# Attention kernel: projections two row blocks at a time, offsets of the first units spread by TensorE, values summed by VectorE

### What does this kernel compute?

```python
q = (x @ Wq).reshape(b, t, h, dh).transpose(0, 2, 1, 3)
k = (x @ Wk).reshape(b, t, h, dh).transpose(0, 2, 1, 3)
gl_v = (x @ Ws).reshape(b, t, h, e)
wv = _topk_mask(gl_v, SEL) * jax.nn.sigmoid(gl_v)
xv = jnp.einsum('btd,edk->btek', x, Wv)
v = jnp.einsum('bthe,btek->bhtk', wv, xv)
scores = jnp.einsum('bhid,bhjd->bhij', q * scale, k)
probs = jax.nn.softmax(scores, axis=-1)
attn = jnp.einsum('bhij,bhjd->bihd', probs, v)
mask_o = _topk_mask((x @ Wd).reshape(b, t, h, e), SEL)
out = jnp.einsum('bthe,bthk,ekd->btd', mask_o, attn, Wo)
```

### What does the change do?

1. Two row blocks are turned in the same step (j = 8, in the last two units also j = 0), each into one bank, and both are projected two steps later into one bank each half. 24 blocks are done inside the loop and 8 behind it. In the loop a turn has four transposes instead of three, over columns that overlap, and one ScalarE copy instead of two.
2. All steps from the third on are seeded by ScalarE; the `pick` matmuls are gone. For the first two steps and for units 1 and 2 the offsets are spread by TensorE (`spread_shift`) into PSUM; ScalarE copies them to SBUF for later steps. Later units use the DMA as before.
3. The values have the experts innermost. GpSimd only weighs them (two multiplications per two row blocks, two buffers); VectorE sums the five experts in one reduction (`add_values`).

```diff
 def turned_in(g):
     u, j = divmod(g, UNIT)
-    if UNIT + 1 <= u < UNIT + 9 and j in (8, 10):
-        return 2 * (u - UNIT - 1) + (j == 10)
-    if u in (NU - 2, NU - 1) and j in (0, 8, 10):
-        return JT + 3 * (u - NU + 2) + (0, 8, 10).index(j)
-    return None
+    n = None
+    if UNIT + 1 <= u < UNIT + 9 and j == 8:
+        n = u - UNIT - 1
+    if u in (NU - 2, NU - 1) and j in (0, 8):
+        n = JT // 2 + 2 * (u - NU + 2) + j // 8
+    return [] if n is None else [2 * n, 2 * n + 1]
...
+def values_added_in(g):
+    u, j = divmod(g, UNIT)
+    if g < 2 * (JT // 2 - 2):
+        return [g // 2 + 2]
+    if j == (2 if u else 12) and u < NU - NCH:
+        return [(u // NCH + 1) * (JT // 2) + 2 * (u % NCH)]
+    if j == 0 and 0 < u <= NU - NCH:
+        return [((u - 1) // NCH + 1) * (JT // 2) + 2 * ((u - 1) % NCH) + 1]
+    return []
...
-IN_TAIL = JT + 6
+IN_TAIL = JT + 8
+BY_TENSOR = 3
...
+    if _j == 12 and _u + 1 < BY_TENSOR:
+        _what += [("shift", _u + 1)] * 2
...
-def seeded(g):
-    n, second = divmod(g, BLOCK)
-    return n > 0 and not (second and any(what in ("turned", "projected") for what, _ in BESIDE[g - 1 - BLOCK]))
...
 # GpSimd
-                def values(t, part):
...
+                def weigh_values(t, j):
                     p, n = divmod(t, JT // 2)
+                    if j == 0:
                         pool.wait_ge(xv_in[t % 3], 16 * (t // 3 + 1))
+                        if t >= 2:
+                            pool.wait_ge(v_ready, t - 1)
+                    e.tensor_tensor(mixed_v[t % 2][:, j], xv_c[t % 3][:, j].unsqueeze(1).to_broadcast([P, 2, DH, E]),
+                                    gates[:, p // PAIRS * JT + 2 * n + j, p % PAIRS * 2:p % PAIRS * 2 + 2, :]
+                                    .unsqueeze(2).to_broadcast([P, 2, DH, E]), ALU.mult).then_inc(v_mixed, 1)
...
 # VectorE
+                def add_values(t):
+                    p, n = divmod(t, JT // 2)
+                    eng.wait_ge(v_mixed, 2 * (t + 1))
+                    if p >= 2:
+                        eng.wait_ge(av_step, PAIR * (p - 1))
+                    v.tensor_reduce(v_sb[p % 2][:, 2 * n:2 * n + 2].rearrange("p j h d -> p (j h) d"),
+                                    mixed_v[t % 2][:].rearrange("p j h d e -> p (j h) d e"), AX.X, ALU.add
+                                    ).then_inc(v_ready, 1)
...
 # TensorE
+                def spread_shift(u, banks):
+                    pe.wait_ge(shift_ready, u + 1)
                     for h in range(2):
                         for i in range(4):
+                            ins = mm(banks[:, h, i * P:(i + 1) * P], shift[:, u % 2, h, i:i + 1].to_broadcast([P, P]),
+                                     ident_r[:], start=(i == 0), stop=True, skip_group_check=True)
+                    return ins
...
-                def shifts(g):
...
-                        mm(s_ps[2 * pair_of(g) + h], pick[HALVES[h], :], shift_t[u % 2][HALVES[h], h, :],
-                           start=True, stop=False)
...
-                    for k in range(3):
-                        w = P if k < 2 else DH
-                        ins = nc.tensor.transpose(bank[0:w, k * P:(k + 1) * P], a[:, k * P:k * P + w], ident[:])
+                    for k, at in enumerate((0, P, XV - P, XV - P)):
+                        if k < 3 or not tail_rows(f):
+                            ins = mm(bank[:, k * P:(k + 1) * P], a[:, at:at + P], ident[:], start=(k == 0), stop=True,
+                                     is_transpose=True, skip_group_check=True)
...
 # ScalarE
-                    a(acc_t[f % 2][:, 0:2, :], bank[:, 0:2 * P].rearrange("p (c n) -> p c n", c=2), ACT.Copy)
-                    a(acc_t[f % 2][0:DH, 2, :], bank[0:DH, 2 * P:3 * P], ACT.Copy).then_inc(turned_out, 1)
+                    a(acc_t[f % 2][:], bank[:, 0:3 * P].rearrange("p (c n) -> p c n", c=3), ACT.Copy).then_inc(turned_out, 1)
```

More of the change, by code:

```diff
@@ L488 @@
 BLOCK = 2
-CONSTS = 7
+CONSTS = 2
 PBUF = 6
@@ L521, in turned_in @@
     u, j = divmod(g, UNIT)
-    if UNIT + 1 <= u < UNIT + 9 and j in (8, 10):
-        return 2 * (u - UNIT - 1) + (j == 10)
-    if u in (NU - 2, NU - 1) and j in (0, 8, 10):
-        return JT + 3 * (u - NU + 2) + (0, 8, 10).index(j)
-    return None
-def projected_in(g):
[L531 to L534, removed]
+    n = None
[4 more added lines that the diff above has]
+    return [] if n is None else [2 * n, 2 * n + 1]
+def projected_in(g):
+    return turned_in(g - BLOCK) if g >= BLOCK else []
+def values_added_in(g):
[7 more added lines that the diff above has]
+    return []
 PROJECTIONS = {}
@@ L552 @@
         _what.append(("sums", _u - 1))
-    if projected_in(_g) is not None:
-        _what.append(("projected", projected_in(_g)))
+    if projected_in(_g):
+        _what.append(("projected", projected_in(_g)[0]))
     if _u and _j == 6:
         _what += [("columns", _u - 1), ("rows", _u - 1)]
-    if turned_in(_g) is not None:
-        _what.append(("turned", turned_in(_g)))
+    if _j == 12 and _u + 1 < BY_TENSOR:
+        _what += [("shift", _u + 1)] * 2
+    _what += [("turned", f) for f in turned_in(_g)]
     BESIDE[_g] = _what
@@ L565, in pair_of @@
     return (n + second) % 2
-def seeded(g):
-    n, second = divmod(g, BLOCK)
-    return n > 0 and not (second and any(what in ("turned", "projected") for what, _ in BESIDE[g - 1 - BLOCK]))
 def seeds(g):
-    return sum(seeded(x) for x in range(g + 1))
+    return g - 1
 def summed(g):
@@ L604, in attend @@
         ones = sb("ones", [P, DH])
-        pick = sb("pick", [P, P], F32R)
         tops = sb("tops", [P, 2, 4, NCH, 2])
@@ L617, in attend @@
         v_sb = [sb(f"v_sb{n}", [P, JT, 2, DH]) for n in range(2)]
-        xv_c = [sb(f"xv_c{n}", [P, 2, E, DH]) for n in range(3)]
-        mixed_v = sb("mixed_v", [P, 2, 2, E, DH])
+        xv_c = [sb(f"xv_c{n}", [P, 2, DH, E]) for n in range(3)]
+        mixed_v = [sb(f"mixed_v{n}", [P, 2, 2, DH, E]) for n in range(2)]
         mixed_o = sb("mixed_o", [P, 2, 2, E, DH])
@@ L636, in attend @@
         mx_full, mx_free = sem("mx_full"), sem("mx_free")
-        shift_ready, shift_turned, shift_0_in, seed_in = sem("shift_ready"), sem("shift_turned"), sem("shift_0_in"), sem("seed_in")
+        shift_ready, shift_turned, shift_copied, seed_in = [sem(n) for n in ("shift_ready", "shift_turned", "shift_copied", "seed_in")]
         shift_out, shift_in = sem("shift_out"), sem("shift_in")
@@ L644, in attend @@
         ident_copied = sem("ident_copied")
-        xv_in, v_link, v_ready = [sem(f"xv_in{n}") for n in range(3)], sem("v_link"), sem("v_ready")
+        xv_in, v_mixed, v_ready = [sem(f"xv_in{n}") for n in range(3)], sem("v_mixed"), sem("v_ready")
         o_link, o_mixed, consts = sem("o_link"), sem("o_mixed"), sem("consts")
@@ L672, in turned_bank, with shift_banks @@
             return s_ps[2 + f % 2] if tail_rows(f) else beside("turned", f)
+        def shift_banks(u):
+            return s_pair[next(pair_of(g) for g in BESIDE if ("shift", u) in BESIDE[g])] if u else s_pair[1]
         def projected_bank(f):
-            return mx_ps[:, f % 2, 0:D] if tail_rows(f) else beside("projected", f)[:, 0:D]
+            if tail_rows(f):
+                return mx_ps[:, f % 2, 0:D]
+            return beside("projected", f - f % 2)[:, f % 2 * D:(f % 2 + 1) * D]
         def x_chunk(key):
@@ L712, in load_values @@
                     if t >= 3:
-                        sp.wait_ge(v_ready, t - 2)
+                        sp.wait_ge(v_mixed, 2 * (t - 2))
                     sp.dma_start(xv_c[t % 3][:], dram["xv_dram"][p // PAIRS, 2 * n:2 * n + 2]
-                                 .rearrange("j p (e k) -> p j e k", e=E)).then_inc(xv_in[t % 3], 16)
+                                 .rearrange("j p (k e) -> p j k e", e=E)).then_inc(xv_in[t % 3], 16)
                 def load_rows(f):
@@ L740, in spread_shift @@
                                  allow_slow_non_contiguous=True).then_inc(shift_out, 16)
[L741 to L744, removed]
+                    sp.wait_ge(shift_out, 16 * (u - BY_TENSOR + 1))
+                    sp.wait_ge(seed_in, seeds(UNIT * (u - 1) - 1))
                     sp.dma_start(shift_t[u % 2][:].rearrange("p h q -> p (h q)").bitcast(F32), shift_row[u % 2].partition_broadcast(P)
@@ L756, in _ @@
                 sp.dma_start(wo_sb[:, 0:2, :], wo[0:2 * P].rearrange("(c p) d -> p c d", p=P)).then_inc(wo_in, 16)
-                sp.dma_start(wo_sb[0:DH, 2, :], wo[2 * P:XV]).then_inc(wo_in, 16)
+                sp.dma_start(wo_sb[DH:P, 2, :], wo[2 * P:XV]).then_inc(wo_in, 16)
                 for t in range(5, JT // 2):
@@ L776, in _ @@
                         load_weights(p + 2)
-                    if j == 8 and u < NU - 1:
+                    if j == 8 and BY_TENSOR - 1 <= u < NU - 1:
                         spread_shift(u + 1)
@@ L783, in _ @@
                                      ).then_inc(parked_out[c], 16)
[L784 to L787, removed]
```

(109 more changed lines are left out.)

### Where does the old version spend its time?

The page is one execution under the profiler, slowest core; times in us unless marked ns, Lnnn a source line. Parts: engine busy times, 40 slices in busy tenths (PEclk is TensorE's granted clock), DMA queues, the critical chain, the costliest instruction groups (busy, mean ns, idle before and its releaser), DMA issues. The chain is left out here.

```text
span 1656.4 us, 23767 instructions
## 1 busy us (share of the span) xinstructions
PE 1534.4 (93%) x7655; PEld 646.3 (39%) x7655; DVE 1090.9 (66%) x1530; ACT 1187.1 (72%) x1516; POOL 1303.9 (79%) x1090
## 2 busy tenths in 40 slices
PE   6987746899999999999999999999999999999997
PEld 5984412233333333333333333333333333333333
DVE  7108944666777777777777777666676667787621
ACT  2322322677888888888888887777777778888773
POOL 1005438577899999999999999888888899997774
PEclk9998976999999999999999999999999999999999
DMA  3003542112112111211122223222212221100112
GB/s 124 0 1 114 168 158 85 42 55 61 54 56 61 55 55 55 62 54 55 55 66 66 65 68 105 74 74 75 74 60 75 76 61 55 30 14 14 33 29 68
DMA packets 100822, 105.63 MB, mean 64 GB/s; under 512 B 38048, under 2 KB 78048, under 8 KB 100192
## 3 DMA queue, kind: packets, MB, share of 16 engines
q1 hardware_dynamic: 100704, 104.18, 20.7%
HBM read 83.58 MB, written 20.57 MB: 63 GB/s over the span
## 5 line engine op out<-in xcount | busy, mean ns | idle before, releaser
L912 DVE TENSOR_REDUCE tops<-mx_ps 128x2 f32<-128x1024 f32 x512 | 625.4, 1221 | 370.2 <-PE mx_ps L1027 369.0
L1212 ACT ACTIVATE probs<-s_ps 128x1024 f32<-128x1024 f32 x512 | 501.0, 1022 | 208.3 <-PE s_ps L1068 104.5
L883 POOL TENSOR_TENSOR sum_hi<-sum_hi,probs 128x512 f32<-128x512 f32 x448 | 575.3, 1284 | 52.5 <-ACT probs L1212 37.9
L1234 ACT ACTIVATE s_ps<-shift_t 128x1024 f32<-128x1024 f32 x477 | 482.0, 1024 | 29.8 <-DMA shift_t<-shift_dram 8.8
L1068 PE MATMUL s_ps<-q_s,k_s 64*128 64x512 f32 x2048 | 496.5, 598 | 3.5 <-ACT s_ps L1234 3.5
L1080 PE MATMUL av<-probs,v_sb 128*64 128x512 f32 x2048 | 492.7, 602 | 0.0
L1027 PE MATMUL mx_ps<-k_hi,q_hi 64*128 64x512 f32 x1024 | 300.4, 583 | 29.7 <-DVE tops L912 27.7
L940 DVE TENSOR_TENSOR sum_ps<-probs,sum_ps 128x512 f32<-128x512 f32 x416 | 287.3, 691 | 32.8 <-ACT probs L1212 13.5
L1068 PEld LDWEIGHTS s_ps<-q_s,k_s 64*128 64x128 f32 x2048 | 182.4, 186 | 151.2 <-ACT s_ps L1234 104.5
L827 POOL TENSOR_TENSOR mixed_v<-xv_c,gates 128x640 f32<-128x640 f32 x128 | 159.4, 1267 | 92.0 <-DMA xv_c<-xv_dram 90.8
L1080 PEld LDWEIGHTS av<-probs,v_sb 128*64 128x64 f32 x2048 | 133.4, 136 | 250.8 <-issue 230.4
(11 more groups left out here) (117 smaller groups left out, 1128.6 us busy)
## 6 DMA issues: line engine op xcount, KB each, us to landing
xc<-x2t_dram SPq DMA_DIRECT2D x60, 512.0 KB, 4.1
xv_c<-xv_dram SPq DMA_DIRECT2D x64, 320.0 KB, 4.4
shift_t<-shift_dram SPq DMA_DIRECT2D x31, 512.0 KB, 4.7
xv_dram<-tok_sb SPq DMA_DIRECT2D x32, 160.0 KB, 1.8
x_sb<-x SPq DMA_DIRECT2D x4, 1024.0 KB, 7.4
x_dram<-x_sb SPq DMA_DIRECT2D x8, 512.0 KB, 5.6
x2t_dram<-xn_t SPq DMA_DIRECT2D x8, 512.0 KB, 3.3
x<-x_dram SPq DMA_DIRECT2D x32, 128.0 KB, 3.8
```

The costliest lines, as they stand in the source:

```text
L883: e.tensor_tensor(a, a0, x, ALU.add).then_inc(hi_added, 1)
L912: v.tensor_reduce(tops[:, u % 2, i, c, :], mx_ps[:], AX.X, ALU.max).then_inc(mx_free, 1)
L1212: a(probs[g % PBUF][:], s_pair[pair_of(g)][:], ACT.Exp, scale=SCALE).then_inc(exp_done, 2)
L1234: a(s_pair[pair_of(g)][:], shift_t[u % 2][:].bitcast(F32), ACT.Copy).then_inc(seed_in, 1)
```

### How long did it take before?

| | us |
|---|---|
| median of 3 runs (range) | 1659.52 (1659.04 to 1661.0) |
| the profiled execution's time | 1658.3 |
| its span | 1656.4 |
| busy: TensorE matmul | 1534.4 (93%) |
| busy: GpSimd | 1303.9 (79%) |
| busy: ScalarE | 1187.1 (72%) |
| busy: VectorE | 1090.9 (66%) |

### What happened to the run time?

Change in run time: +0.8%.

The changed kernel took 1672.0 us (median of 4 runs, 1671.0 to 1677.0) against 1659.5 us (1659.0 to 1661.0): a ratio of 1.008, 95% interval 1.0062 to 1.0098, 12.5 us slower. It lies outside the range (1636 to 1659) and on the other side of the forecast.

The account below looks back on a forecast made before the run. The prediction took the middle to be bound by TensorE (busy 138.63 of 140 us). Its terms, -20 + 9 - 6 + 6 - 2 = -13 us, gave likeliest 1647 us, range 1636 to 1659.

Parts of the forecast that it names:

- The stop at the start: At the start, GpSimd's weighing of block pair 7 waits for VectorE's sum of pair 5, delaying the seventh exponential: 6 us, once.
- The rival that it named: At the start and each unit, VectorE's 1280-element sums stop the maxima, lower clock costs 20 us more: 1667 us; slower 0.11.
- 35 pairs of pick matmuls removed: In 35 of 512 steps ScalarE copies offsets instead of TensorE's picks: 0.58 us per pair saves 20 us (28 at 0.80).
- the forecast's other terms: Whole kernel, all terms except the 6 us stop at the start: -20 + 9 - 6 - 2 us.
- Added transposes and offset matmuls: On TensorE, 24 fourth-block transposes and 24 offset-spreading matmuls, priced like 128-column transposes (three take 0.55 us), cost 9 us.
- Offsets of units 1 and 2 by TensorE: At units 1 and 2, offsets through TensorE and PSUM arrive in time, removing unit 1's 6.46 us DMA wait: 6 us saved.
- No wait of the new chain: Inside the loop, the longest new chain takes some 2.2 us against about 3.4 us of work in front: no wait.
- The tail: Behind the loop, two blocks fewer save 5.4 us but cost about 4 inside; with one copy per block, 2 saved.
- Nothing from a freer GpSimd outside the start: Outside the start, GpSimd loses about 3 us of work per block pair but was not waited for: no gain.

### Why was the prediction wrong?

The main cause of the slowdown is the place that VectorE's first eight sums of the values have in its program: two behind the 16 first maxima, and one at the end of each of the first six iterations of two steps. With the eight sums moved between the first maxima, and nothing else changed, the kernel took 1652.0 us instead of 1672.0. Two things waited for them in turn. The DMA queue brings the tokens of the next projections behind the values, and the last load of values hangs on the third sum, that of pair 2 of the row blocks, counted from 0 (at 281.6 us, though GpSimd had weighed the pair by 274.5): TensorE waited 10.6 us for tokens. And GpSimd makes its first addition of exponentials behind its last weighing, which hangs on the sixth sum, that of pair 5 (at 316.2 us, weighed by 304.3); without that addition the seventh exponential may not be written: ScalarE waited 12.6 us. With only the tokens moved ahead in the DMA queue the kernel took 1661.6 us, and the second wait (11.5 us) stayed. GpSimd's longest standstill, 32.5 us with its two buffers full before the very first sum, looks like the cause and by the timeline is not what the two waits ended with; no run moved only some of the sums.

Point by point:

- **The stop at the start: 6 us forecast, about 20 measured.** This is the step that turned the sign. The forecast saw the second wait (GpSimd's first addition behind its last weighing, behind VectorE's sum of pair 5) and put it at 6 us. That is the length of the last link alone: 5.9 us from the sum of pair 5 to the exponential. But ScalarE had been idle for 6.7 us when this sum began, since in VectorE's program it stands behind the maxima and additions of its iteration; together the wait is 12.6 us, and the exponentials of steps 6 and 7 came 10.4 us later behind those of steps 2 to 5 than in the kernel before. The forecast missed the first wait, which made the way from the exponential of step 0 to those of steps 2 and 3 11.9 us longer: it followed two engines and not the DMA queue, which has one order for values and tokens. The rival that it named (VectorE too late for the maxima, in every unit, 1667 us) is not what happened: TensorE's wait for freed maxima is 29.3 us against 27.7, and from unit 1 to unit 13 nothing is lost. That its time comes near the measured one is chance.
- **35 pairs of pick matmuls removed: 20 us forecast, 2 to 8 measured.** The term was mis-sized. It took the busy time per pair of the maxima matmuls (0.58 us) as the price. Doubling the picks in the kernel before cost 8.5 us, 0.24 us per added pair; the first pair costs less, 0.05 us where the distances around it can be compared in the kernel before (2.27 against 2.22 us) and 0.23 us at most against the shortest in the changed one (2.04). The units in which most of the picks had stood (17 to 24, 24 pairs) became 2.2 us shorter together, 0.09 per pair, with all else that changed there. On busy times of TensorE the Trainium skill, Perfetto Trace Analysis, Tensor Engine Instruction, says that their ends are estimated by the profiler. No run here shows an end itself; what the traces show is 26.3 us of busy time for 33 pairs, to which as many again added 7.6. Even without the stop the change gains 6 to 8 us (1653.5 with the values left on GpSimd, 1652.0 with the sums moved), and not the 19 that the forecast's other terms add up to.
- **Added transposes and offset matmuls: 9 us forecast.** Also too high: the eight transposes of two blocks take 1.09 us together, the six of before took 0.55 us twice, so the 24 added transposes cost nothing that can be seen. The offset matmuls did: 16 in 3.64 us instead of 8 in 1.94 for the first steps, and eight in 1.11 us at unit 1. With as much at unit 2 that is an estimate of 4 us for all 24, from their busy times.
- **Offsets of units 1 and 2 by TensorE: 6 us forecast, 4.5 measured at unit 1 and about 3 with unit 2.** The mechanism held at unit 1. With the values left on GpSimd the wait of 6.46 us for the offsets' DMA is gone and the sums of unit 0 are copied 5.8 us earlier, of which 1.3 were there before. At unit 2 ScalarE waited 3.10 us for scores instead of 1.45, and the lead shrank to 4.7 us.
- **No wait of the new chain (two blocks projected, two additions on VectorE, copy of the offsets, scores).** Held for TensorE. ScalarE does wait for VectorE's additions, 12 times and at most 1.8 us, 21.0 us in all, but between 1032 and 1641 us TensorE waited only 1.3 us for copied offsets.
- **The tail: 2 us forecast, 2.2 measured.** The two additional blocks inside the loop cost 3.4 us between units 28 and 30, net of all else that changed there, and the distance from the kernel before falls from +18.7 us at the last unit's sums to +13.1 at the end of the span: 5.6 back, 2.2 on balance. From one block of the tail to the next are 2.67 us instead of 2.72, as the timeline of the changed kernel shows:

```profile
1649.88 0.55 PE L1080 MATMUL s_ps<-ident,acc 128*128 128x128 f32 x3
...
1652.55 0.55 PE L1080 MATMUL s_ps<-ident,acc 128*128 128x128 f32 x3
```

- **Nothing from a freer GpSimd outside the start.** Nearly: in units 14 to 16, around the change to the second batch, the changed kernel gains 2.3 us, and the kernel with the values on GpSimd gains nothing. In that stretch (870 to 1010 us) of the kernel before ScalarE had waited 2.8 us and TensorE 1.6 us for GpSimd's sums; in the changed kernel both waits are gone.

The measured sum, as distances between the two profiled executions at ScalarE's copy of each unit's sums: +18.6 at unit 0, +1.1 to unit 1, -2.3 in units 14 to 16, -2.2 up to unit 24, +0.5 to unit 28, +3.4 for two blocks, and -6.0 from unit 30 to the end, together 13.1 us.

What is not settled: with the sums well placed the copy of unit 0's sums came 2.1 us ahead of the kernel before, with the values on GpSimd 5.8 us. Of the 3.7 us between them 1.4 are there at the first offsets (271.44 against 270.05 us) and 2.0 at the exponentials of step 6. Each is a single execution, though, the second of them 4.9 us below the median of its kernel, so the difference need not be one of the kernels. The two best variants, the eight sums moved (1652.0 us) and the values left on GpSimd (1653.5 us), have the same ratio of 0.9965 and can't be told apart.

### What carries over to other kernels?

When work moves from one engine to another, what it needs first is its place in the new engine's program, then its duration: write down for the first few buffers who may go on only after whom, through the DMA queue too, until the ring of buffers closes. The longest standstill need not be the one that costs: here it stood before the first sum (32.5 us), while the waits of 10.6 and 12.6 us hung on the third and the sixth. When a wait is estimated, begin at the time from which the waiting engine is idle and not at the last link of the chain (12.6 us against 5.9). And the price of a few matmuls in a dense stretch is not their busy time (0.80 us per pair). Doubling them gives the price of more (0.24), and the distance between the starts around them what taking them away is worth (0.05 to 0.23).

### What did the runs show of the hardware?

- A multiplication on GpSimd of the same 640 elements takes 1.50 us with the experts innermost (runs of 5, each gate read in turn) against 1.27 us with runs of 64 (one gate for the whole run): over 128 of them the engine is busy 192.2 us against 159.4. No run changed the runs and the reading of the gates apart.
- A pair of half-height matmuls of 512 columns between others shows 0.80 us of busy time. The first such pair added 0.05 us where it could be compared, a second 0.22 (0.24 over the whole kernel). By the Trainium skill, TensorE: Matmul & The Clock Gate, Part 3: Packing small matmuls — row/col tiling, matmuls in separate row groups run at the same time in the array. The traces agree: the second pair's two matmuls added no more than one matmul of 512 columns on all rows takes (eight in 1.94 us, 0.24 each). In the kernel with the picks doubled from the first scores to the next product are 2.49 us, against 2.27 with one pair and 2.22 with none:

```profile
1068.62 1.02 PE L1069 MATMUL s_ps<-q_s,k_s 64*128 64x512 f32 x4
1069.08 1.02 PE L1060 MATMUL s_ps<-shift_t,pick 64*128 64x512 f32 x4
1069.93 1.02 PE L1069 MATMUL s_ps<-q_s,k_s 64*128 64x512 f32 x4
...
1071.11 1.94 PE L1081 MATMUL av<-probs,v_sb 128*64 128x512 f32 x8
```

- A stop of TensorE costs more than itself, since the granted clock falls or stays low behind it. It was 0.66 between 270 and 300 us, with the stop of 10.6 us in it, and 0.83 between 320 and 340 us, in and behind the stop of 7.8 us, where with the values on GpSimd it was 0.83 and 1.00. Behind the first stop eight projection matmuls took 3.35 us instead of 1.94, behind the second eight score matmuls 3.38 instead of 1.88.
